# One mask product for two heads of a bank, and keys by token from transposed keys, in a two-layer attention kernel

**Profiler page.** How to read it: one execution, slowest core, us unless ns; L and a number is a source line. 1 busy time by engine, 2 the same in 40 slices (tenths; PEclk the granted TensorE clock), 3 DMA queues, 4 the chain that set the end, 5 groups by cost and what they waited for, 6 DMA issues and landing times. The chain is left out here.

```text
span 1910.9 us, 38756 instructions
## 1 busy us (share of the span) xinstructions
PE 1688.4 (88%) x12272; PEld 994.5 (52%) x12272; DVE 1505.7 (79%) x4003; ACT 848.9 (44%) x2043; POOL 339.0 (18%) x596
## 2 busy tenths in 40 slices
PE   0679777998999979998999979999899989997987
PEld 0336434654565535755566545755456545755634
DVE  8687778788889778887889778886889788787643
ACT  0265156244644366253654356252753457242341
POOL 0004003220221112220221102221212201321020
PEclk9979879999999989998999989999899999999998
DMA  5241403223322303323131502323023502300500
GB/s 186 43 68 17 51 13 46 35 35 46 46 36 35 45 14 46 47 35 46 30 38 29 66 14 46 46 35 46 13 36 47 67 12 36 46 2 1 79 2 11
DMA packets 76162, 76.14 MB, mean 40 GB/s; under 512 B 8559, under 2 KB 74399, under 8 KB 75935
## 3 DMA queue, kind: packets, MB, share of 16 engines
q1 hardware_dynamic: 63278, 60.92, 23.2%
q10 hardware_dynamic: 12672, 12.58, 2.3%
HBM read 17.77 MB, written 4.19 MB: 11 GB/s over the span
## 5 line engine op out<-in xcount | busy, mean ns | idle before, releaser
L868 PE MATMUL ps<-ST 111*128 111x256 bf16 (+7 forms) x1024 | 270.1, 323 | 61.8 <-ACT E L1208 27.3
L1208 ACT ACTIVATE E<-ps,NM 128x256 f32<-128x256 f32 (+3 forms) x512 | 258.1, 513 | 94.4 <-DVE NM L1546 67.8
L1539 DVE TENSOR_REDUCE BM<-ps 128x8 f32<-128x512 f32 (+2 forms) x384 | 229.7, 598 | 35.9 <-PE ps L869 33.7
L1590 DVE TENSOR_REDUCE TM<-ps 128x1 f32<-128x384 f32 (+3 forms) x384 | 210.3, 594 | 43.0 <-PE ps L869 42.3
L1790 POOL TENSOR_SCALAR_AFFINE_SELECT E<-E 128x512 f32<-128x512 f32 x128 | 81.9, 640 | 874.8 <-ACT E L1226 874.7
L1240 ACT ACTIVATE E<-ps 128x1024 f32<-128x1024 f32 (+3 forms) x256 | 170.0, 702 | 140.9 <-PE ps L973 86.2
L1801 POOL TENSOR_SCALAR_AFFINE_SELECT E<-E 128x256 f32<-128x256 f32 x256 | 129.8, 514 | 514.7 <-ACT E L1240 513.4
L869 PE MATMUL ps<-M,idb 128*128 128x128 bf16 x1024 | 210.8, 232 | 0.0
L868 PEld LDWEIGHTS ps<-ST 96*128 96x128 bf16 (+1 forms) x1024 | 104.6, 103 | 196.6 <-issue 80.0
L1069 PE MATMUL ps<-WgT,hTB 128*128 128x352 f32 x512 | 165.0, 470 | 2.2 <-ACT hTB L1156 1.7
L1631 DVE RECIPROCAL rd<-ps 128x512 f32<-128x512 f32 x32 | 107.3, 3353 | 41.6 <-PE ps L959 21.9
(11 more groups left out here) (181 smaller groups left out, 3034.2 us busy)
## 6 DMA issues: line engine op xcount, KB each, us to landing
ST<-PT SPq DMA_DIRECT2D x384, 128.0 KB, 6.0
xn_keys<-in_x ACTq DMA_DIRECT2D x8, 512.0 KB, 3.9
xA<-in_x ACTq DMA_DIRECT2D x8, 512.0 KB, 3.9
out<-xC ACTq DMA_DIRECT2D x8, 512.0 KB, 3.1
ST<-MXT SPq DMA_DIRECT2D x192, 4.0 KB
E<-in_fc_q SPq DMA_DIRECT2D x2, 1024.0 KB
Wqkv<-in_wqkvT SPq DMA_DIRECT2D x2, 768.0 KB
mlp<-in_w_down SPq DMA_DIRECT2D x1, 704.0 KB, 6.7
```

The source lines that it names most:

```text
L868: pe.matmul(d, ST[0:K, 0, p, c * P:(c + 1) * P], ST[0:K, 1, p, 0:w], start=True, stop=False)
L1208: ins = act.activation(E[:, i % 4, jj, 0:w], slot(now, key)[:, n * T // 2:n * T // 2 + w], ACT.Exp, bias=NM[:, i % 4, jj:jj + 1], accum_ou ...
L1539: return bm, counted(dve.tensor_reduce(bm, d.rearrange("p a (g n) -> p a g n", n=SEG), X, ALU.max))
L1590: dve.tensor_reduce(TM[:, c, positions], d, X, ALU.max, negate=True).then_inc(frees(now, key), 1)
```

**Starting point.**

- median of 3 runs: 1915.15 us (1913.39 to 1919.42)
- profiled execution, its own time: 1912.64 us
- its span in the trace: 1910.9 us
- TensorE matmul busy: 1688.4 us (88%), 12272 instructions
- TensorE weight load busy (overlaps): 994.5 us (52%)
- VectorE busy: 1505.7 us (79%)
- ScalarE busy: 848.9 us (44%)
- GpSimd busy: 339.0 us (18%)
- mask products, line 869: 1024, 210.8 us busy, mean 232 ns
- projection by token, line 852, 512 columns (layer 0): 128 records, 58.6 us busy
- copy of keys by token, line 1190, 256 columns: 32, mean 379 ns
- granted TensorE clock, mean: 0.954

**Reference program.**

```python
q, k, v = ...                       # [b, 16, 512, 16], from the normed input
scores = q @ k.T / sqrt(16), causal
out_t = softmax(scores within this segment and the one before) @ v
att = softmax(scores)
awc = att.reshape(b, H, r, seg, L) * exp(index_decays)
pcs = awc.sum(axis=-2)              # key weights of every segment
w = decayed running sum of pcs over segments, normed
kv = einsum('bhrs,bshd,bshe->brhde', w, k, v)     # needs k and v by token
out_lin = einsum('brlhd,brhde->bhrle', qc, kv)
x = x + (tw * out_t + (1 - tw) * out_lin) @ Wc.T
```

**Patch.** The mask is added once for the two heads of a shared bank, by one product of the identity and a doubled `M1` that writes the diagonal blocks of both heads; the start flag is set for the first head of the bank alone. Layer 0's projection by token makes values only, two chunks of tokens in a bank, as layer 1's does. The keys by token are made from the projected keys `("qk", 0, hh, 1)`: ScalarE copies them to `WK`, TensorE transposes `WK` in eight blocks into two banks, and ScalarE copies these to `KTM` in one instruction. The scheduler's steps are changed to match, and the table of priorities has new values throughout, so the whole order of instructions is another.

```diff
-TOKEN_STEPS = (NC, 2)
+TOKEN_STEPS = 2
 EARLIER = {
-    ...
+    ...
 }
     def begins(self, L):
...
+                if L == 0 and x == 1:
+                    self.add("ACT", b, ("kc", hh), 0.6, [("PE", key), ("PE", ("kv", 1, NSEG - 1))])
...
-            self.add("ACT", t, ("vals", L, c), (0.42, 0.6)[L], [("PE", ("tok", L, c))], frees=("tok", L, c) if L == 1 else None)
-            if L == 0:
-                self.add("ACT", t, ("keys", c), 0.42, frees=("tok", L, c))
+            self.add("ACT", t, ("vals", L, c), 0.6, [("PE", ("tok", L, c))], frees=("tok", L, c))
+        if L == 0:
+            self.add("PE", "keysT", ("kT",), 1.05, [("ACT", ("kc", 1))], 2)
+            self.add("ACT", "keysT", ("kT",), 0.92, [("PE", ("kT",))], frees=("kT",))
...
-            self.add("PE", front, key, n * (w + P) * PE_COLUMN + 0.05, ready, 1)
+            self.add("PE", front, key, n * (w + P) * PE_COLUMN + 0.06 * n, ready, 1)
...
-        M1 = sb("M1", [P, P], BF16)
+        M1 = sb("M1", [P, 2, P], BF16)
...
                     def by_token(L, n):
...
-                        lo, each = ((D, 1), (2 * D, 2))[L]
-                        for c in range(each):
+                        for c in range(2):
                             for k in range(2):
-                                mm = pe.matmul(slot(now, key)[:, c * D:c * D + 3 * D - lo], hT[:, k, (each * n + c) * P:(each * n + c + 1) * P],
-                                               Wqkv[L][:, k, lo:3 * D], start=(k == 0), stop=(k == 1))
+                                mm = pe.matmul(slot(now, key)[:, c * D:(c + 1) * D], hT[:, k, (2 * n + c) * P:(2 * n + c + 1) * P],
+                                               Wqkv[L][:, k, 2 * D:3 * D], start=(k == 0), stop=(k == 1))
...
                     def scores(L, i, heads):
...
-                            pe.matmul(d, ST[0:K, 0, p, c * P:(c + 1) * P], ST[0:K, 1, p, 0:w], start=True, stop=False)
-                            mm = pe.matmul(d[:, c * P:w], idb[:, :], M1[:, :], start=False, stop=True)
-                        full(mm)
+                            pe.matmul(d, ST[0:K, 0, p, c * P:(c + 1) * P], ST[0:K, 1, p, 0:w], start=(n == 0), stop=False, skip_group_check=True)
+                        n = len(heads)
+                        d = slot(now, key).rearrange("p (a n) -> p a n", a=n)[:, :, c * P:w]
+                        full(pe.matmul(d, idb[:, :], M1[:, 0:n, :], start=False, stop=True, skip_group_check=True))
...
+                    def keys_by_token():
+                        yield ("kT",)
+                        start_group(("kT",), [])
+                        pe.wait_ge(*keys_kept.at(now.next_element(), 2))
+                        for c in range(NC):
+                            for hh in range(2):
+                                mm = pe.transpose(slot(now, ("kT",))[:, c * D + hh * P:c * D + (hh + 1) * P], WK[:, hh, c * P:(c + 1) * P], idf[:, :])
+                        full(mm)
...
                     def begin(L, element):
...
+                                if L == 0 and x == 1:
+                                    yield ("kc", hh)
+                                    wait_filled(("qk", 0, hh, 1))
+                                    if 1 in now.turn.stages:
+                                        act.wait_ge(*group_filled(now, ("kv", 1)))
+                                    act.activation(WK[:, hh, :], slot(now, ("qk", 0, hh, 1)), ACT.Copy).then_inc(keys_kept.sem, 1)
                                 yield ("p1", L, hh, x)
...
-                            ins = act.activation(values, d[:, (1 - L) * D:512].rearrange("p (j s e) -> p j s e", s=2, e=DH), ACT.Copy)
-                            if L == 0:
-                                yield ("keys", n)
-                                ins = act.activation(KTM[:, n, :], d[:, 0:D], ACT.Copy)
-                            ins.then_inc(frees(now, key), 1)
+                            act.activation(values, slot(now, key).rearrange("p (j s e) -> p j s e", s=2, e=DH), ACT.Copy)\
+                                .then_inc(frees(now, key), 1)
+
+                    def keys_by_token():
+                        yield ("kT",)
+                        wait_filled(("kT",))
+                        act.activation(KTM.rearrange("p c d -> p (c d)"), slot(now, ("kT",)), ACT.Copy).then_inc(frees(now, ("kT",)), 1)
```

More of the change, by code:

```diff
@@ L176, in begins @@
         b, t = f"begin{L}", f"tok{L}"
-        other = [("PE", ("qk", 1, hh, x)) for hh in range(2) for x in range(2)] + [("PE", ("tok", 1, c)) for c in range(TOKEN_STEPS[1])]
+        other = [("PE", ("qk", 1, hh, x)) for hh in range(2) for x in range(2)] + [("PE", ("tok", 1, c)) for c in range(TOKEN_STEPS)]
         values = [("PE", ("V", 1, 15)), ("PE", ("V", 0, 15)), ("PE", ("kv", 1, NSEG - 1))] if L == 0 else \
@@ L194, in begins @@
                 self.add("SP", b, ("place", L, hh, x), 0.7, [("DVE", ("rb", L, hh, x)), ("PE", last)], late=4.5)
-        for c in range(TOKEN_STEPS[L]):
+        for c in range(TOKEN_STEPS):
             self.add("PE", t, ("tok", L, c), 1.8, [("ACT", ("hT", L))] + values, 1)
-            self.add("ACT", t, ("vals", L, c), (0.42, 0.6)[L], [("PE", ("tok", L, c))], frees=("tok", L, c) if L == 1 else None)
-            if L == 0:
-                self.add("ACT", t, ("keys", c), 0.42, frees=("tok", L, c))
+            self.add("ACT", t, ("vals", L, c), 0.6, [("PE", ("tok", L, c))], frees=("tok", L, c))
+        if L == 0:
+            self.add("PE", "keysT", ("kT",), 1.05, [("ACT", ("kc", 1))], 2)
+            self.add("ACT", "keysT", ("kT",), 0.92, [("PE", ("kT",))], frees=("kT",))
     def placed(self, L, hh):
@@ L642, in build @@
         placing = ctx.enter_context(nc.semaphore("placing"))
+        keys_kept = Signal("transposed_keys_kept", 2, 1)
         rows_loaded = Signal("fixed_stack_rows_loaded", 0)
@@ L1011, in tokens @@
                     def tokens(L):
-                        for n in range(TOKEN_STEPS[L]):
+                        for n in range(TOKEN_STEPS):
                             yield ("tok", L, n)
                             by_token(L, n)
+                    def keys_by_token():
[6 more added lines that the diff above has]
+                        full(mm)
                     def front(L):
@@ L1114, in turn @@
                           {"begin0": begin(0, now.next_element()), "begin1": begin(1, now), "front0": front(0), "front1": front(1),
-                           "tok0": tokens(0), "tok1": tokens(1), "kw": key_weight_sums(), "parts0": parts(0), "parts1": parts(1), "wT": weights(),
+                           "tok0": tokens(0), "tok1": tokens(1), "keysT": keys_by_token(), "kw": key_weight_sums(), "parts0": parts(0), "parts1": parts(1), "wT": weights(),
                            "P0": tiles(0), "P1": tiles(1), "V0": values(0), "V1": values(1), "kv": states(),
@@ L1179, in tokens @@
                     def tokens(L):
-                        for n in range(TOKEN_STEPS[L]):
+                        for n in range(TOKEN_STEPS):
                             key = ("tok", L, n)
-                            d = slot(now, key)
-                            values = VP[:, n * NC // TOKEN_STEPS[L]:(n + 1) * NC // TOKEN_STEPS[L], :, :]\
-                                .rearrange("p c j (k e) -> p (c j) k e", e=DH)[:, :, 0:4:3, :]
+                            values = VP[:, 2 * n:2 * n + 2, :, :].rearrange("p c j (k e) -> p (c j) k e", e=DH)[:, :, 0:4:3, :]
                             yield ("vals", L, n)
                             wait_filled(key)
-                            ins = act.activation(values, d[:, (1 - L) * D:512].rearrange("p (j s e) -> p j s e", s=2, e=DH), ACT.Copy)
-                            if L == 0:
-                                yield ("keys", n)
-                                ins = act.activation(KTM[:, n, :], d[:, 0:D], ACT.Copy)
-                            ins.then_inc(frees(now, key), 1)
+                            act.activation(values, slot(now, key).rearrange("p (j s e) -> p j s e", s=2, e=DH), ACT.Copy)\
[4 more added lines that the diff above has]
+                        act.activation(KTM.rearrange("p c d -> p (c d)"), slot(now, ("kT",)), ACT.Copy).then_inc(frees(now, ("kT",)), 1)
                     def next_input():
@@ L1329, in turn @@
                     drive(now.turn.order["ACT"],
-                          {"begin0": begin(0, now.next_element()), "begin1": begin(1, now), "tok0": tokens(0), "tok1": tokens(1),
+                          {"begin0": begin(0, now.next_element()), "begin1": begin(1, now), "tok0": tokens(0), "tok1": tokens(1), "keysT": keys_by_token(),
                            "x0": next_input(),
@@ L1399, in _ @@
                 o = 2 * P
-                dve.tensor_copy(M1[:, :], stage_c[:, o:o + P])
+                for k in range(2):
+                    dve.tensor_copy(M1[:, k, :], stage_c[:, o:o + P])
                 dve.drain().then_inc(setup_vec.sem, 1)
```

**Effect.** New time over old: 1.0322, so slower.

The changed kernel takes 1978.78 us (median of 6 runs, 1975.36 to 1980.45) against 1915.8 us of the kernel before on the same chip: a ratio of 1.0322 with a 95% interval of 1.0307 to 1.0336, 3.2% slower. The traces' spans are 1973.6 and 1910.9 us.

The account below looks back on a forecast made before the run. TensorE was taken to bound the kernel; keys by token (19 us) and mask (1 to 3 us) gave 20 to 22 us less work, about 17 us of it at the end: 1898 us, range 1880 to 1915.

Parts of the forecast that it names:

- The sum: Whole kernel: 20 to 22 us less TensorE work, of which about 17 us was expected at the end.
- a rival with a chance of 0.12: Whole instruction order reshuffled: 4 us of TensorE idle in each of nine turns, about 1930 us; slower had chance 0.12.
- TensorE bounds the kernel, so a microsecond off it is worth most of one: Steady stretch: TensorE busy 192.06 of 200 us, so a microsecond off it saves most, not all, of one.
- 2.4 us as forecast: Layer 0's keys by token: TensorE relieved of about 2.4 us an element, 19 us over eight.
- a small discount: VectorE, at 86% of the stretch, and bank hand-overs take up some of the 20 to 22 us, leaving about 17.
- The mask is worth 1 to 3 us: Two-head banks: four instructions become three, streamed columns stay; 1 to 3 us in all for 256 merged pairs.
- ScalarE is about even: ScalarE copies an element: eight go, 3.0 us; two of values, two of keys and one of 1,024 columns come, 3.4 us.
- the wait for the last state product and the two-bank group: In the slower case, the new key copy waits for the last state product; transposes need two adjacent banks of six.

**Why the prediction was wrong.**

The forecast was 1898 us, between 1880 and 1915; the kernel takes 1978.78. Two steps failed. The sum took 17 us of TensorE work off the time and had no term for the new order of the instructions; that order was left to a rival with a chance of 0.12, and it cost 58 us. And the 17 us themselves, a saving on the engine that is busiest on average, were worth nothing in the old order.

**The main cause is the new order of the instructions, not the new work.** With the new work put into the old order the kernel took 1920.56 us; with the old work put into the new order it took 1997.14 us. The order, with the choice of banks that goes with it, costs between 58 us (with the new work) and 81 us (with the old: 1997.14 less 1916.23).

**What in the order costs it is the distance between a chain of DMA transfers and its reader.** The new priorities run layer 0's probabilities about 41 us later in a turn. Layer 1's projected parts may be placed in the shared stack only after them, and layer 1's scores, which used to come 36 us behind the start of placing, now come 15.5 us behind it, with no room. TensorE waits there for the transfers twice a turn (33.3 us in twelve waits, none before), and behind each wait its clock is granted at 0.50 for about 3 us, where it read 1.00 throughout before. With layer 1's placing cut from 24 to 8 of its transfers of parts a turn, order and banks unchanged, the changed kernel took 1924.2 us, 55 less, and its steady turn fell from 228.8 to 220.7 us. The same cut left the old order's steady turn at 218.6 and saved 7.6 us in all. About 47 us are thus shown to be this wait and what follows from it. The other 2.3 us of a steady turn were not isolated; they lie behind the last of layer 1's scores, from where the turn lasts 76.7 us with the new order and the short placing and 74.1 us in the kernel before.

Point by point:

- *TensorE bounds the kernel, so a microsecond off it is worth most of one.* This step failed even with the order held. In the old order the new work brought nothing (ratio 1.0021). Its size was right: the by-token products and transposes at the end of a turn went from 7.4 to 5.0 us, 2.4 us as forecast. All of the 2.4 us were saved in the last 18 us of a turn, ahead of the last transposes, and those cannot start before VectorE's FP4 rounding is done. In the kernel before TensorE came to them 0.7 us after VectorE, so 0.7 us was the most that could be gained; with the new work in the old order VectorE was 0.4 us later itself, and they start 210.4 us into a turn in place of 210.6. VectorE at 171.28 of 200 us was read as a small discount, where it had the whole of that stretch: with the keys by token left out altogether TensorE only waited longer there, 2.36 us, and the kernel took 1927.42 us. In the new order the by-token products also stand ahead of the last transposes, but there TensorE, with the old work, came to these 4.0 us after VectorE; the products took 3.4 us less, 0.6 us were left, and the same work was worth some 18 us (1997.14 to 1978.78). A steady turn fell by 3.7 us, more than the 2.4 us of work, so that not all of it is shown to be this. An engine's mean load of 96% does not say which of its instructions lie on the path.
- *The mask is worth 1 to 3 us.* Reading the pace of starts was right in kind: with the merged mask alone the kernel took 1917.04 against 1916.23 us, which is not told from zero. The Trainium skill, "TensorE: Matmul & The Clock Gate", section "Wait — 56ns, not 53.3ns?", gives a fixed cost of about 2.5 ns a product beyond its columns at 2.4 GHz. By that the 256 products dropped would be an estimated 0.6 us. The trace agrees in that mask and 128-column score products start 0.06 us apart.
- *ScalarE is about even.* The copies that go and come were sized rightly: 34.0 us before, 36.9 us after, where 3 us more were expected. Its whole busy time went from 848.9 to 858.5 us; no loss was traced to it. With the key copies left out as well, the kernel was not faster (1927.42 us).
- *The order is reshuffled, and 4 us of idle in each turn would give 1930.* This rival named the cause, at a chance of 0.12, but with the wrong mechanism: the wait for the last state product and the two-bank group, where it was the placing of the other layer's operands, which the diff does not touch. It was priced at less than half of the 10.4 us that a steady turn lost.

One thing stays open. In the old order the new work had 0.8 us of a steady turn in hand when the last scores started and lost it by the last probabilities. There a tile of layer 1 waits 0.58 us for the exponential of the tile before, whose bank it was given in part, and a later one 0.34 us for VectorE's rounding of projected keys to leave its bank; in the kernel before neither waits, and from here on VectorE is the 0.4 us late that it still is at the end of the turn. So part of the missing gain may be the scheduler's choice of banks. The old order with the old banks was not tried.

**What to carry to other kernels.**

Where a change also rebuilds a static order, price the two apart: run the new work in the old order, and the old work in the new one. Before crediting a saving, find the stretch in which the work stands and ask which engine leads there. And write down, for each chain of DMA transfers, how much room lies between its start and its first reader: the Trainium skill, "DMA: Bandwidth & Descriptors", section "Rules for kernel authors", advises to issue early and wait late, and here 36 us of room cost nothing while 15.5 us of room cost about 47 us of the program.

**What the runs showed of the hardware.**

- Thirteen transfers on the sync queue take 8.8 us to issue, and their reader starts 6.8 us after the last of them; with five issues the queue is through in 3.6 us.
- The same idle time can bring the clock down or not. With the keys by token left out, TensorE waited 2.35 us near the end of each of five steady turns. In two of them the following 6 us were granted 1.00, in three 0.72, and there the same last steps took 9.5 us in place of 7.8. The 6 us that ended with the wait had TensorE busy for the same 3.65 us in all five, so the wait alone does not decide it, and no run shows what does.
- Behind a wait of 2.2 or 3.4 us for transfers, the granted clock was 0.50 for about 3 us in the changed kernel.
- Merging 256 pairs of products of 128 columns into products of 256 columns changed the program by less than the runs can tell (1917.04 against 1916.23 us): back to back, they went at the pace of their columns.
